# Splitting layer 1's down products into rounded and rest parts

**Profiler page.** One profiled execution on the slowest core, in us unless ns is written; L12 is line 12 of the kernel. 1 busy time (PEld: TensorE's weight loads), 2 busy tenths in 40 slices (PEclk: granted clock), 3 DMA queues, 4 the chain that ended last, 5 costly groups with the idle time before them and its releaser, 6 DMA issues.

```text
span 519.1 us, 10077 instructions
## 1 busy us (share of the span) xinstructions
PE 450.8 (87%) x3132; PEld 388.2 (75%) x3133; DVE 254.2 (49%) x799; ACT 252.5 (49%) x580; POOL 233.9 (45%) x255
## 2 busy tenths in 40 slices
PE   6898789979999989999988979969999999999800
PEld 3787655567777775787876869959999999999700
DVE  1155468845666664265676857323333323332136
ACT  2455661235666653456445164414555555655334
POOL 3005645205555563200646767731655556555610
PEclk9998989999999999999996689989999999999955
DMA  9999971102222205300101111131234323321179
GB/s 236 368 355 350 381 238 41 38 15 73 78 72 74 60 19 148 106 2 0 43 26 42 47 47 51 48 105 42 76 101 142 109 77 113 114 80 30 40 203 285
DMA packets 66129, 58.12 MB, mean 112 GB/s; under 512 B 9484, under 2 KB 53151, under 8 KB 66098
## 3 DMA queue, kind: packets, MB, share of 16 engines
q1 hardware_dynamic: 58402, 44.12, 28.6%
q0 software_dynamic: 7168, 12.56, 7.4%
q10 hardware_dynamic: 528, 1.05, 0.7%
HBM read 30.35 MB, written 29.59 MB: 115 GB/s over the span
## 4 chain that ended last, share of the span: by engine, by line
PE 69%; DVE 8%; issue 8%; DMA 5%; POOL 5%; ACT 2%; SPq 0%; POOLq 0%; DVEq 0%; ACTq 0%
PE PS L1570 14%; PE PS L1229 8%; PE PS L1286 6%; PE PS L1490 4%; POOL rows L584 4%; PE PS L1560 4%; PE PS L1558 4%; PE PS L1559 4%; PE PS L1366 3%; PE PS L1318 3%; PE PS L1528 2%; PE PS L1327 2%; PE PS L1351 2%; PE PS L1353 2%; PE PS L1352 2%
## 5 line engine op out<-in xcount | busy, mean ns | idle before, releaser
L602 POOL DMA_INDIRECT back<-grp_y,grp_i x80 | 79.5, 994 | 72.6 <-DVE grp_y L1186 60.1
L584 POOL DMA_INDIRECT rows<-disp,slot x64 | 63.5, 992 | 66.8 <-DVE slot L1032 46.5
L1570 PE MATMUL PS<-w2r,act 128*128 128x128 f32 x640 | 77.7, 275 | 0.0
L1570 PEld LDWEIGHTS PS<-w2r,act 128*128 128x128 f32 x640 | 74.7, 192 | 0.0
L561 POOL DMA_INDIRECT back<-act,blk_i x48 | 46.9, 976 | 54.6 <-DVE act L975 34.7
L758 ACT ACTIVATE act<-PS,b1r 128x256 f32<-128x256 f32 x160 | 62.6, 473 | 14.7 <-PE PS L1560 14.7
L1186 DVE TENSOR_TENSOR grp_y<-PS,b2r 128x256 f32<-128x256 f32 x40 | 17.0, 425 | 89.7 <-PE PS L1570 89.7
L550 POOL DMA_INDIRECT rows<-disp,slot x32 | 32.0, 1001 | 57.4 <-issue 48.4
L612 ACT ACTIVATE xh<-PS 128x256 fp32r<-128x256 f32 (+1 forms) x48 | 20.1, 418 | 62.2 <-PE PS L1229 62.2
L1558 PE MATMUL PS<-xh,w1h 128*128 128x256 f32 x160 | 48.3, 302 | 0.0
L1560 PE MATMUL PS<-xh,w1l 128*128 128x256 f32 x160 | 45.2, 283 | 0.0
(11 more groups left out here) (241 smaller groups left out, 949.5 us busy)
## 6 DMA issues: line engine op xcount, KB each, us to landing
rows<-zrow SPq DMA_DIRECT2D x32, 260.0 KB, 5.0
grp_x<-rows SPq DMA_DIRECT2D x40, 130.0 KB, 2.6
w_raw<-in_f_gate_up SPq DMA_DIRECT2D x8, 512.0 KB, 9.4
back<-zrow SPq DMA_DIRECT2D x8, 512.0 KB
back<-back SPq DMA_DIRECT2D x16, 256.0 KB, 5.0
blk_x<-rows SPq DMA_DIRECT2D x48, 65.0 KB, 1.9
acc<-in_x SPq DMA_DIRECT2D x8, 256.0 KB, 5.6
y0g<-back SPq DMA_DIRECT2D x8, 256.0 KB, 3.1
```

The costliest lines, as they stand in the source:

```text
L584: gp.indirect_dma_start(rows1, bass.IndirectOffsetOnAxis(ap=slot[:, k, t:t + 1], axis=0), disp[:, t, :], None, bounds_check=E1 * CAP - 1, ...
L602: gp.indirect_dma_start(back1, bass.IndirectOffsetOnAxis(ap=grp_i[v % NX][:, u:u + 1], axis=0), grp_y[k][:, u, :], None, bounds_check=last ...
L1570: last = mm(PS[5 + k][:, u * P:(u + 1) * P], act[k][:, c, u * P:(u + 1) * P], w2r[e][:, c, :], start=c == 0, stop=c == C1 - 1)
```

**Old kernel.**

| | before |
|---|---|
| time, median of 3 runs | 518.02 us |
| the profiled execution's time | 521.25 us |
| its span | 519.1 us |
| TensorE busy (matmuls) | 450.8 us, 87% |
| TensorE busy (weight loads) | 388.2 us, 75% |
| VectorE busy | 254.2 us, 49% |
| ScalarE busy | 252.5 us, 49% |
| GpSimd busy | 233.9 us, 45% |
| down products of layer 1 (L1570), busy | 77.7 us in 640 records |

**Task.**

```python
expert_in = jnp.einsum('nec,nh->ech', dispatch, x)
hmid = jax.nn.silu(jnp.einsum('ech,ehf->ecf', expert_in, w1) + b1[:, None, :])
expert_out = jnp.einsum('ecf,efh->ech', hmid, w2) + b2[:, None, :]
y = jnp.einsum('nec,ech->nh', combine, expert_out)
shared = jax.nn.silu(x @ sw1 + sb1) @ sw2 + sb2
out = y + SHARED_SCALE * shared
```

**Modification.**

`act` is split into `act_h` (`fp32r`, copied by ScalarE two blocks at a time) and `act_l` (the rest, subtracted by VectorE). `w2` is split once an expert into `w2h` and `w2l` by VectorE. Each of the 8 down products of a stage becomes three: `act_h` by `w2h`, `act_h` by `w2l`, and `act_l` by `w2h`, all of 128 columns. In the call `mm(out, a, b)` the second argument is the one that is loaded as weights. VectorE adds the bias to a stage's result one stage later in its own program, between its two subtractions. The buffers `featT` and `y0g` now share their memory with the new ones.

```diff
@@ -114,7 +114,11 @@
 
 
         acc = sb("acc", [P, NT, H])
-        featT = sb("featT", [P, T])
+        with nc.sbuf_tensor("featT", [P, T], fp32) as featT:
+            pass
+        assert 4 * C1 * UP == T
+        act_h = [sb(f"act_h{k}", [P, C1, UP], fp32r) for k in range(2)]
+        act_l = [sb(f"act_l{k}", [P, C1, UP], fp32r) for k in range(2)]
         disp = sb("disp", [P, NT, ROW])
 
         with ExitStack() as layer0:
@@ -133,7 +137,11 @@
         sw1h = sb("sw1h", [P, F1], fp32r)
         sw1l = sb("sw1l", [P, F1], fp32r)
         back = [[sb(f"back{k}_{g}", [P, G, H]) for g in range(NG)] for k in range(TOP_K)]
-        y0g = [sb(f"y0g{k}", [P, G, H]) for k in range(4)]
+        with ExitStack() as residuals:
+            y0g = [residuals.enter_context(nc.sbuf_tensor(f"y0g{k}", [P, G, H], fp32)) for k in range(4)]
+        w2h = [sb(f"w2h{k}", [P, C1, H], fp32r) for k in range(2)]
+        w2l = [sb(f"w2l{k}", [P, C1, H], fp32r) for k in range(2)]
+        assert C1 == G
         nrm = [sb(f"nrm{k}", [P, G, H]) for k in range(2)]
         w1r = [sb(f"w1r{k}", [P, F1]) for k in range(2)]
         w1h = [sb(f"w1h{k}", [P, F1], fp32r) for k in range(2)]
@@ -344,6 +352,9 @@
         w_sp = sem("w_sp")
         q_gu = sem("q_gu")
         q_sl = sem("q_sl")
+        q_hi = sem("q_hi")
+        q_lo = sem("q_lo")
+        w2_sp = sem("w2_sp")
         q_dn = sem("q_dn")
         q_oc = sem("q_oc")
         q_ix = sem("q_ix")
@@ -757,6 +768,10 @@
                         eng.wait_ge(q_gu, q * (C1 // 2) + (c // 2 + 1))
                     sc.activation(act[k][:, c, 0:UP], PS[1 + k * (C1 // 2) + c // 2][:, (c % 2) * UP:(c % 2 + 1) * UP],
                                   ACT.Silu, bias=b1r[e][:, c:c + 1]).then_inc(q_sl, 1)
+                    if c >= 2:
+                        pair = slice(2 * c - 4, 2 * c - 2)
+                        eng.wait_ge(q_sl, q * C1 + (2 * c - 2))
+                        cp(act_h[k][:, pair, :], act[k][:, pair, 0:UP]).then_inc(q_hi, 1)
 
             def q_stage(q, b, it48=0, last=False):
                 if not last:
@@ -1179,6 +1194,19 @@
                 dve.wait_ge(w_sp, e2 + 1)
                 v.tensor_tensor(w1l[k][:, :], w1r[k][:, :], w1h[k][:, :].bitcast(fp32), ALU.subtract).then_inc(w_sp, 1)
 
+            def act_low(q, k, half):
+                pair = slice(2 * half, 2 * half + 2)
+                dve.wait_ge(q_hi, q * 2 + (half + 1))
+                v.tensor_tensor(act_l[k][:, pair, :], act[k][:, pair, 0:UP], act_h[k][:, pair, :].bitcast(fp32),
+                                ALU.subtract).then_inc(q_lo, 1)
+
+            def split_down(k, loaded, e):
+                dve.wait_ge(wb_ld[k], loaded)
+                v.tensor_copy(w2h[k][:, :, :], w2r[k][:, :, :]).then_inc(w2_sp, 1)
+                dve.wait_ge(w2_sp, e + 1)
+                v.tensor_tensor(w2l[k][:, :, :], w2r[k][:, :, :], w2h[k][:, :, :].bitcast(fp32),
+                                ALU.subtract).then_inc(w2_sp, 1)
+
             def q_result(q, k, e, turn=None):
                 dve.wait_ge(q_dn, q + 1)
                 if turn is not None:
@@ -1186,15 +1214,26 @@
                 v.tensor_tensor(grp_y[k][:, :, :], PS[5 + k][:, 0:UP].rearrange("p (u h) -> p u h", h=H),
                                 bc(b2r[e][:, :].unsqueeze(1), [P, U, H]), ALU.add).then_inc(q_oc, 1)
 
-            def q_stage(q, b, it2=0, itg=0, it4=0, it16=0):
+            def late_result(q, b, itg=0):
+                q_result(q, b % 2, b // GPE % 2, itg + b // 2 if b >= 2 else None)
+
+            def q_stage(q, b, it2=0, itg=0, it4=0, it16=0, it48=0):
+                act_low(q, b % 2, 0)
+                if not (isinstance(q, int) and q == 0):
+                    late_result(q - 1, b - 1, itg)
+                act_low(q, b % 2, 1)
                 if not (isinstance(q, int) and q + 2 >= NQ):
                     q_index((b + 2) % NX, it2 + (b + 2) // NX)
                     q_low(q + 2, b % 2)
-                q_result(q, b % 2, b // GPE % 2, itg + b // 2 if b >= 2 else None)
-                if b % (2 * GPE) == 1:
+                last_pair = isinstance(q, int) and q + GPE >= NQ
+                if b % (2 * GPE) == 2:
                     split_weights(1, it16 + 16 * (b // (2 * GPE) + 1), it4 + (b // (2 * GPE) * 4 + 2))
-                if b % (2 * GPE) == GPE + 1 and not (isinstance(q, int) and q + GPE >= NQ):
+                if b % (2 * GPE) == GPE + 2 and not last_pair:
                     split_weights(0, it16 + 16 * (b // (2 * GPE) + 2), it4 + (b // (2 * GPE) * 4 + 4))
+                if b % (2 * GPE) == 3:
+                    split_down(1, it48 + 48 * (b // (2 * GPE) + 1), it4 + (b // (2 * GPE) * 4 + 2))
+                if b % (2 * GPE) == GPE + 3 and not last_pair:
+                    split_down(0, it48 + 48 * (b // (2 * GPE) + 2), it4 + (b // (2 * GPE) * 4 + 4))
 
             split_weights(0, 16, 0)
             q_index(0, 0)
@@ -1202,13 +1241,15 @@
             add1(NG - 1)
             q_index(1, 0)
             q_low(1, 1)
-            for q in range(2):
+            split_down(0, 48, 0)
+            for q in range(4):
                 q_stage(q, q)
             with dve.Fori(0, E1 // 2 - 1) as it:
                 for u in range(2 * GPE):
-                    q_stage(it * (2 * GPE) + (2 + u), 2 + u, it * 2, it * GPE, it * 4, it * 16)
-            for q in range(2 + (E1 // 2 - 1) * 2 * GPE, NQ):
+                    q_stage(it * (2 * GPE) + (4 + u), 4 + u, it * 2, it * GPE, it * 4, it * 16, it * 48)
+            for q in range(4 + (E1 // 2 - 1) * 2 * GPE, NQ):
                 q_stage(q, q)
+            late_result(NQ - 1, NQ - 1)
 
 
             for g in range(NG):
@@ -1561,17 +1602,23 @@
                     if c % 2 == 1:
                         last.then_inc(q_gu, 1)
 
-            def q_down(q, k, e, first=False):
-                pe.wait_ge(q_sl, q * C1 + C1)
+            def q_down(q, k, e, first=False, weights=None):
+                if weights is not None:
+                    pe.wait_ge(w2_sp, weights)
                 if not first:
                     pe.wait_ge(q_oc, q - 1)
                 for u in range(U):
+                    y = PS[5 + k][:, u * P:(u + 1) * P]
                     for c in range(C1):
-                        last = mm(PS[5 + k][:, u * P:(u + 1) * P], act[k][:, c, u * P:(u + 1) * P],
-                                  w2r[e][:, c, :], start=c == 0, stop=c == C1 - 1)
+                        if u == 0 and c % 2 == 0:
+                            pe.wait_ge(q_lo, q * 2 + (c // 2 + 1))
+                        high, low = (a[k][:, c, u * P:(u + 1) * P] for a in (act_h, act_l))
+                        mm(y, high, w2h[e][:, c, :], start=c == 0, stop=False)
+                        mm(y, high, w2l[e][:, c, :], start=False, stop=False)
+                        last = mm(y, low, w2h[e][:, c, :], start=False, stop=c == C1 - 1)
                 last.then_inc(q_dn, 1)
 
-            def q_stage(q, w, e, we, k, turn, weights=None, first=False, last=False):
+            def q_stage(q, w, e, we, k, turn, weights=None, downs=None, first=False, last=False):
 
                 pe.wait_ge(q_xl, q + 1)
                 if not last:
@@ -1580,11 +1627,12 @@
                     pe.wait_ge(w_sp, weights)
                 q_up(q, w, e)
                 if not (isinstance(q, int) and q == 0):
-                    q_down(q - 1, 1 - w, we, first=first)
+                    q_down(q - 1, 1 - w, we, first=first, weights=downs)
 
             def q_args(b, it2=0, it4=0):
                 return (b % 2, b // GPE % 2, (b - 1) // GPE % 2, (b + 1) % NX, it2 + (b + 1) // NX,
-                        it4 + 2 * (b // GPE + 1) if b % GPE == 0 else None)
+                        it4 + 2 * (b // GPE + 1) if b % GPE == 0 else None,
+                        it4 + 2 * ((b - 1) // GPE + 1) if (b - 1) % GPE == 0 else None)
 
             pe.wait_ge(s_sl, C1 * (NG - 1) + 1)
             q_tr(0, 0)
```

**Outcome.** The edit cost 6.8% of the run time.

The changed kernel takes 552.17 us, the median of 10 runs (548.14 to 556.05), beside 516.8 us for the kernel before on the same chip (514.99 to 518.93, 10 runs). The ratio is 1.0683, with a 95% interval of 1.0647 to 1.0719: 35.4 us slower.

A forecast was written before the change was run, and what follows sets the result against it. The prediction took TensorE's instructions, with weight loads pricing the narrow rounded products, to bound the kernel: 518 us before, plus 32 for 40 longer down products, plus 2 for the last stage's chain, gives 552 us, range 542 to 563.

The forecast's parts named there:

- TensorE sets the stage: Layer 1's experts, 40 stages: TensorE has no idle time between 410 and 430 us, so its own instructions set the stage.
- A rounded product costs its weight load: Down products: loading 128x128 rounded weights takes 0.10 to 0.11 us, which 128 moving columns do not hide.
- The down product goes from 1.79 to 2.6 us: Each stage's down product: 24 x 0.108 = 2.6 us, 0.8 us more, times 40 stages 32 us.
- The work on ScalarE and VectorE does not bind, and the last stage costs 1.5 us: Added copies (about 1.6 us a stage) and subtractions fit a 4.2 us stage; only the last stage's chain adds 1.5 us.
- The last stage's term: Behind the last stage, the longer chain was to cost some 1.5 us, entered as 2 in the sum.
- The sum: Whole kernel: 518 + 32 + 2 = 552 us, with a chance of 0.85 for slower.
- The rivals: Down products at other prices: 505 us (faster, chance 0.12) or 662 us (far on the slow side, no chance of its own).
- A rounded product at half of the price of one with 256 columns (505 us): Down product: load no limit, 24 x 0.06 = 1.44 us, kernel 518 - 14 + 1 = 505 us; faster had chance 0.12.
- Rounded products as dear as full-precision ones (662 us): Down product: narrow rounded products at full precision's price, 24 x 0.224 = 5.4 us, kernel 662 us; no separate chance.

**Why the prediction was right.**

The forecast was 552 us (542 to 563), slower; it measured 552.17 us, 35.4 us above the kernel before at 516.8. The main cause is the weight loads: the change turned 8 full-precision products a stage, each of them two records with a load each, 0.112 us apart, into 24 rounded products that each load 128x128 weights anew. That is 24 loads in place of 16, and such a load takes 0.11 us, where streaming 128 columns takes at most 0.06. So a stage went from 3.43 to 4.30 us in the mean, times 40. With only 64 of the 128 columns streamed the kernel still took 553.82 us with products 0.11 us apart; with only 64 columns loaded and all 128 streamed they stood 0.06 us apart and the kernel took 513.95 us.

- **TensorE sets the stage.** Right. It has no idle time from 370 to 490 us before or after, and with all the new copies, subtractions and waits but the old full-precision products the kernel took 519.94 us, 1.0039 times the kernel before (1.0002 to 1.0076).
- **A rounded product costs its weight load.** Right, and it was the step that carried the forecast. It was read from two neighbouring loads after a transpose, 0.11 us apart, and from products of 8 columns whose records still took 0.10 us each. The Trainium skill, page "TensorE: Matmul & The Clock Gate", section "LDWEIGHTS (loading the stationary operand)", gives a load as its number of columns divided by 1.2, in ns. An estimate by that rule is 107 ns for 128 columns and 53 for 64; the trace agrees with 0.11 us for the first, and for the second shows that the load is at most 0.06 us.
- **The down product goes from 1.79 to 2.6 us.** Slightly short: it measured 2.71, because the products stand 0.112 us apart and not 0.108. Of the 0.92 us more, a little came back in the rest of the stage, the transposes and the product with `w1`: 1.58 us where 3.44 less 1.79 had left 1.65. In the mean a stage grew by 0.87 us, which put 35 us where the forecast had 32.
- **The work on ScalarE and VectorE does not bind, and the last stage costs 1.5 us.** The first half is right at this stage length, though the work was sized too large: the two copies of 512 columns were put at 1.6 us a stage, and ScalarE gained 1.2 us a stage, from 1.9 to 3.1 (it was busy for 67.41 us of the 120 from 370 to 490 us before, and for 101.79 of the 140 from 370 to 510 after). The last stage's term was too large as well: ahead of the last down product TensorE waited 0.45 us, and nowhere else in the stages for more than 0.2.
- **The sum.** Good luck made it fit to 0.2 us. The forecast growth was 34 us (32, and 1.5 rounded up to 2) and 35.4 were measured; the sum stood on 518 us for the kernel before, which over 10 runs measured 516.8.
- **The rivals.** A rounded product at half of the price of one with 256 columns (505 us) would need the load to be no limit; that price, 0.06 us, does appear, but only once the load is halved. Rounded products as dear as full-precision ones (662 us) would need 0.224 us each; they take half.

The two kernels with cheaper down products, the one that loads only 64 columns a product (513.95 us) and the one that loads `w2` and streams 256 slots, with half as many products (511.73 us), ended some 10 us above their own forecasts of 504 and 501 us. About 4 us of each were a later start of the stages in that one execution, ahead of everything that was edited. Some 5 us were missing in the stages. There the step that missed was to price TensorE alone: with stages near 3.1 us ScalarE was busy 19 of 20 us, and in the kernel that loads 64 columns the scattering of results by GpSimd and its transfers was the chain of waits from 383 to 445 us, in the other from 362 to 481 us.

**What to carry to other kernels.**

Price a chain of TensorE products by the larger of two numbers, the load of its weights and the streaming of its columns, and read both from neighbours' starts, not from durations or busy shares. Splitting the full-precision down product in three paid here only once each part streamed enough columns to hide its load: 256 columns cost 0.119 us a product and 128 cost 0.112, so narrow ones pay for 256 and get half. Where the narrow side can't be widened, swapping what is loaded and what streams halves the loads: it took the down product from 2.71 to 1.45 us, under the 1.79 of full precision, though its result comes out transposed, and what turning it back costs was not measured.

A profiled execution is one execution. The stages of these kernels began up to 4.9 us apart with nearly the same work ahead of them, so compare a stretch that holds the change, from its first instruction to its last, before comparing spans.

**What the runs showed of the hardware.**

- Rounded (`fp32r`) products on 128x128 weights start 0.11 us apart with 64 streamed columns and with 128, and 0.12 us apart with 256. With 128x64 weights and 128 columns they start 0.06 us apart. All at a granted clock of 1.00.
- A weight load stands in the trace with a duration of 0.19 us while loads start every 0.11 us, and 0.14 us while they start every 0.06 us. The duration is no price.
- Two neighbouring products that use the same weights, as `act_h` by `w2h` and `act_h` by `w2l` do, each have a load of their own in the trace, at full price.
